# Row sums of the softmax taken by ScalarE's exponentials instead of a VectorE reduction, in four of six attentions

## The chip, the cores and the metric

The program runs on all 8 NeuronCores of one Trainium2 chip. Each core works on its own 4 of the 32 sequences and none waits for another. The metric is the device time of the slowest core in microseconds (us). Engines are called by their short names in the rows: PE is TensorE (PEld its weight loads), DVE is VectorE, ACT is ScalarE, POOL is GpSimd, SP is SyncE, which here only starts DMAs.

## The reference, cut to what matters

Four small transformer blocks follow each other on `x` of 32 sequences x 128 tokens x 256 features, everything in float32. They hold six attentions in all (numbered 0 to 5), each with 16 heads:

```
block 0: x1 = LN(x + att0(x, x, causal));  x2 = LN(x1 + att1(x1, context));  LN(x2 + relu-MLP(x2))
block 1: x1 = LN(x + att2(x, x, mask) Wo); x2 = LN(x1 + att3(x1, context) Wo); LN(x2 + gelu-MLP(x2))
block 2: LN(x + att4(x, context) Wo)       # 16 heads of 64 features
block 3: LN(x + att5(x, context) Wo)       # 16 heads of 16 features

att: scores = Q K^T / sqrt(dk) (+ mask);  p = exp(scores - rowmax);  out = (p / rowsum(p)) V
```

What the change is about is `rowsum(p)`: one sum over 128 keys for each query and head.

## The kernel before, in words

A core holds 4 sequences, called lanes 0 to 3, and takes each through the attentions one after the other; the lanes overlap, so that at any time several lanes stand at different attentions. The heads of one lane in one attention are split into 4 units of 4 heads; a unit's scores fill one PSUM bank of 128 queries x 512 columns (4 heads x 128 keys).

A unit of attentions 2 to 5 goes through these steps: PE computes the scores ("S"); DVE takes the row maxima ("max"); ACT writes the exponentials into an SBUF buffer `Pr`, one instruction for each of the 4 heads, with the negated maximum as bias ("exp"); DVE adds up the 512 columns to 4 sums and inverts them ("sums", a TENSOR_REDUCE at L1285 and a RECIPROCAL at L1291); POOL multiplies the probabilities by the inverse ("scale", L1459); PE transposes them ("TP", L679); ACT or DVE copies the transposed block from PSUM to SBUF (L1025 on ACT, L1091 on DVE); PE multiplies by V ("PV"); the result is copied (`OT`, `OnT`), goes through the output weights ("E3") and the layer normalisation ("LN" and "LN end" on DVE, "rstd" on POOL). In attentions 0 and 1 there is no "sums" and no "scale": a column of ones in V gives the sums in the PV product, and the division comes later. In attentions 0 and 2, whose mask is a square, DVE adds the mask and takes the maximum in one custom instruction for each head (L1273), and ACT's exponentials work in place in SBUF (L1008); in the others they read PSUM (L1016).

The engines run independent instruction streams and meet at semaphores. What each does in which order is written out by hand in a table of numbers, `PLACES`: for each engine and attention, a step's place for each of the four lanes; an engine takes its steps by rising place. A copy from PSUM that either engine can do stands in the table of the one that does it. Rings of buffers bound how far one step may run ahead: `psum` and `prec` hold the sums and their inverses of 4 units, `Pr` has 16 buffers, the 8 PSUM banks are shared by everything. DMAs matter little here: weights come in ahead of their use, mostly in the first 60 us.

The lines that the change touches are the ACT branch for "exp" and the DVE branch for "sums":

Of the kernel before, what the change touches and what calls it, by code (L numbers as in the profile page):

```python
# [14 lines left out]
ALU = mybir.AluOpType  # L15
# [7 lines left out]
P = 128  # L23
# [90 lines left out]
def wide(n):  # L114
# [36 lines left out]
    ),  # L151
    "ACT": (
# [149 lines left out]
def pick(engine, kinds):  # L302
    return [it for it in ORDER[engine] if it[0] in kinds]
# [1219 lines left out]
```

## Time and profile before

| what | value |
|---|---|
| device time, median of 3 runs | 301.08 us (300.91 to 301.77) |
| profiled execution, its own time | 304.08 us |
| its span (slowest core, core 1) | 302.4 us; the other cores 297.8 to 299.3 us |
| PE busy | 290.0 us (96%) |
| DVE busy | 239.2 us (79%) |
| ACT busy | 212.0 us (70%) |
| POOL busy | 132.8 us (44%) |
| granted TensorE clock | 0.994 to 0.998 on the eight cores |

A busy share is an average over the whole span; what counts is which engine is waited for in a stretch. The ends of matmuls are modelled, so that a PE shown as busy may still have room. The chain that ended last is followed back from the last instruction to what released each step.

### The profile page before, as it was taken

Reading aid. Unit: us, or ns where it says so; the run is one execution under the profiler, and the core shown is the slowest. Engines: PE = TensorE matmul, PEld = TensorE weight load, DVE = VectorE, ACT = ScalarE, POOL = GpSimd, SP = SyncE. Lnnn points to the kernel's source line nnn. Section 1 sums busy time; section 2 is a strip of 40 time slices with the busy share of each in tenths; the row PEclk is TensorE's granted clock in tenths of the full one; section 3 lists DMA queues with packets and bytes.
Section 4 is the critical chain, followed back from the end, with each engine's and each line's share of the span. In section 5 each row is a group of like instructions: output and inputs, shape, how many; then the busy total and the mean of one; then the engine's idle time right before and its main releaser. Section 6 shows DMA issues by size and latency. Waiting matters only on the chain.

```text
span 302.4 us, 8478 instructions; the slowest of 8 cores (297.8 to 302.4 us)
## 1 busy us (share of the span) xinstructions
PE 290.0 (96%) x2968; PEld 248.3 (82%) x2968; DVE 239.2 (79%) x776; ACT 212.0 (70%) x654; POOL 132.8 (44%) x204
## 2 busy tenths in 40 slices
PE   7999998999999999999999999999999999999992
PEld 3887786789867887788989899998888898779881
DVE  4499987788899999997867387797545689979786
ACT  1289998274899999997988584981246478457770
POOL 2110241126625676874538233771302514673772
PEclk9999999999999999999999999999999999999998
DMA  6999997000100000400001200000000000000001
GB/s 159 285 299 179 291 318 304 19 2 3 37 2 0 4 0 2 142 1 2 2 1 27 114 4 2 0 3 2 0 2 1 2 0 3 2 2 1 2 3 69
DMA packets 8826, 17.34 MB, mean 57 GB/s; under 512 B 848, under 2 KB 5712, under 8 KB 8144
## 3 DMA queue, kind: packets, MB, share of 16 engines
q1 hardware_dynamic: 8784, 16.80, 18.8%
q8 instruction: 24, 0.39, 0.5%
q14 instruction: 18, 0.15, 0.1%
HBM read 16.28 MB, written 0.52 MB: 56 GB/s over the span
## 4 chain that ended last, share of the span: by engine, by line
PE 89%; ACT 5%; issue 2%; DMA 2%; DVE 1%; POOLq 0%; SPq 0%; POOL 0%; ACTq 0%; DVEq 0%
PE bank L674 54%; PE bank L679 14%; PE bank L808 6%; PE bank L846 4%; PE bank L684 3%; ACT Pr L1008 3%; PE bank L790 3%; PE bank L870 2%; PE bank L835 2%; DMA W<-w_k 2%; ACT Pr L1025 1%; PE bank L821 1%; ACT Pr L1016 1%; DVE stats L1332 0%; DVE bank L1312 0%
## 5 line engine op out<-in xcount | busy, mean ns | idle before, releaser
L1016 ACT ACTIVATE Pr<-bank,nmax 128x128 f32<-128x128 f32 x256 | 71.2, 405 | 21.6 <-DVE nmax L1278 19.6
L1459 POOL TENSOR_TENSOR Pr<-Pr,prec 128x512 f32<-128x512 f32 x64 | 65.6, 1040 | 34.9 <-DVE prec L1291 34.3
L674 PE MATMUL bank<-XT,W 128*128 128x128 f32 x512 | 66.8, 283 | 2.1 <-DMA W<-w_k 0.9
L674 PEld LDWEIGHTS bank<-XT,W 128*128 128x128 f32 x512 | 62.5, 196 | 7.5 <-issue 4.5
L1278 DVE TENSOR_REDUCE nmax<-bank 128x4 f32<-128x512 f32 x64 | 40.8, 682 | 17.2 <-PE bank L821 8.3
L679 PE MATMUL bank<-C,Pr 128*128 128x128 f32 x384 | 53.1, 275 | 0.3 <-ACT Pr L1008 0.3
L1025 ACT ACTIVATE Pr<-bank 128x512 f32<-128x512 f32 x75 | 42.6, 620 | 12.1 <-PE bank L679 11.9
L679 PEld LDWEIGHTS bank<-C,Pr 128*128 128x128 f32 x384 | 43.7, 142 | 6.7 <-issue 3.7
L1431 POOL TENSOR_SCALAR rstd<-mv 128x1 f32<-128x1 f32 x32 | 6.1, 190 | 96.0 <-DVE mv L1337 95.6
L1285 DVE TENSOR_REDUCE psum<-Pr 128x4 f32<-128x512 f32 x64 | 43.1, 674 | 3.6 <-ACT Pr L1016 2.8
L1008 ACT ACTIVATE Pr<-Pr,nmax 128x128 f32<-128x128 f32 x128 | 40.7, 411 | 2.0 <-DVE nmax L1273 1.9
L674 PE MATMUL bank<-CT,W 128*128 128x128 f32 x192 | 24.3, 276 | 0.0
L674 PEld LDWEIGHTS bank<-CT,W 128*128 128x128 f32 x192 | 22.9, 192 | 1.0 <-issue 0.7
L808 PE MATMUL bank<-K,Q 32*128 32x256 f32 x320 | 22.9, 399 | 0.6 <-ACT Pr L1025 0.5
L674 PE MATMUL bank<-W,CT 128*128 128x512 f32 (+1 forms) x64 | 23.4, 491 | 0.0
L1435 POOL TENSOR_TENSOR rstd<-rstd,half 128x1 f32<-128x1 f32 x32 | 17.7, 552 | 2.7
L674 PE MATMUL bank<-W,H 128*128 128x256 f32 x80 | 18.7, 381 | 0.0
L808 PEld LDWEIGHTS bank<-K,Q 32*128 32x128 f32 x320 | 14.7, 184 | 4.6 <-issue 2.2
L1091 DVE COPY Pr<-bank 128x512 f32<-128x512 f32 x21 | 14.2, 682 | 3.5 <-PE bank L679 3.2
L1340 DVE SCALAR_TENSOR_TENSOR bank<-bank,mv,RV 128x256 f32<-128x256 f32 x32 | 15.8, 493 | 1.1
L933 ACT ACTIVATE XT<-bank 128x256 f32<-128x256 f32 x16 | 6.2, 390 | 14.8 <-PE bank L684 14.7
L674 PEld LDWEIGHTS bank<-W,H 128*128 128x128 f32 x80 | 14.7, 190 | 1.9 <-issue 0.2
(118 smaller groups left out, 485.9 us busy)
## 6 DMA issues: line engine op xcount, KB each, us to landing
RV<-row_vec SPq DMA_DIRECT2D x1, 2304.0 KB, 18.8
W<-w_k SPq DMA_DIRECT2D x5, 256.0 KB, 13.2
W<-w_q SPq DMA_DIRECT2D x5, 256.0 KB, 13.5
W<-w_v SPq DMA_DIRECT2D x5, 256.0 KB, 13.1
W<-w_f SPq DMA_DIRECT2D x1, 1024.0 KB, 14.5
W<-w_g SPq DMA_DIRECT2D x1, 1024.0 KB, 17.6
W<-w_k SPq DMA_DIRECT2D x1, 1024.0 KB, 21.0
W<-w_v SPq DMA_DIRECT2D x1, 1024.0 KB, 14.3
```

What stands on the lines that cost most here:

```text
L674: last = pe.matmul(dst, a, b, start=(k == 0), stop=(k == len(lhsTs) - 1))
L679: last = pe.transpose(dst[:, i * P:(i + 1) * P], src[:, i * P:(i + 1) * P], ident)
L808: last = pe.matmul(scores_of(u)[:, 2 * c * P:2 * (c + 1) * P], q[rows, c * P:(c + 1) * P], k2[rows, c, :, :], start=(c == 0), stop=(c == 1 ...
L1008: last = act.activation(p[:, i * P:(i + 1) * P], p[:, i * P:(i + 1) * P], ACT.Exp, bias=nm[:, i:i + 1], scale=-1.0)
L1016: last = act.activation(p[:, i * P:(i + 1) * P], scores_of(u)[:, i * P:(i + 1) * P], ACT.Exp, bias=nm[:, i:i + 1])
L1025: act.activation(p[:, :], tile_of(it)[:, :], ACT.Copy).then_inc(tile_act, 1)
L1091: dve.tensor_copy(p[:, :], tile_of(it)[:, :]).then_inc(tile_dve, 1)
L1278: dve.tensor_reduce(on_ring(nmax, "max", u)[:, :], scores_of(u)[:, :].rearrange("p (h t) -> p h t", t=P), AX_X, ALU.max, negate=True).then ...
L1285: dve.tensor_reduce(on_ring(psum, "sums", u)[:, :], Pr[P_HOME[("exp", u)]][:, :].rearrange("p (h t) -> p h t", t=P), AX_X, ALU.add).then_i ...
L1340: dve.scalar_tensor_tensor(out=y, in0=y, scalar=m[:, 0:1], in1=like(row(name + "g"), *key), op0=ALU.subtract, op1=ALU.mult).then_inc(centr ...
L1435: pool.tensor_tensor(r[:, :], r[:, :], half[:, :], ALU.pow).then_inc(rstd_done, 1)
L1459: pool.tensor_tensor(p, p, on_ring(prec, "sums", u)[:, :].unsqueeze(2).to_broadcast([P, UH, P]), ALU.mult).then_inc(p_scaled, 1)
```

## The change

In attentions 2 to 5 each of the four exponential instructions of a unit now also gives the sum of its own row, through the accumulator output of the instruction (`accum_out`), straight into one column of `psum`. VectorE's TENSOR_REDUCE over the unit is gone, with the semaphore between it and the reciprocal; the reciprocal itself stays on VectorE and now waits for the exponentials alone. `psum` has 8 buffers instead of 4, since ACT writes it ahead of DVE; a unit's exponentials wait until the reciprocal of the unit 8 earlier is done. Attentions 0 and 1 compute what they did.

The table `PLACES` is new throughout. Beside new places it moves copies between the two engines that read PSUM. Counted over the whole program, ACT does 52 of the 96 copies of transposed probabilities instead of 75, and DVE 44 instead of 21; 10 copies of `XT` (of 24 on ACT), 3 of `CT` and 5 of `OT` also go from ACT to DVE, while 2 of `OnT` and one of V go from DVE to ACT.

```diff
-         {"K": (313, 366, 428, 554), "max 0": (322, 386, 450, 574), "max 3": (326, 378, 458, 581),
-          "max 1": (329, 403, 446, 605), "sums 0": (339, 436, 475, 602), "max 2": (361, 389, 442, 611),
+         {"K": (304, 367, 422, 545), "max 2": (315, 377, 450, 565), "max 3": (319, 393, 441, 568),
+          "max 1": (324, 380, 468, 574), "max 0": (332, 407, 446, 589), "sums 2": (353, 432, 516, 603),
...
+    "summed": [it[1] for it in pick("ACT", {"exp"}) if att(it[1] // UNITS) not in NO_OUT_WEIGHT],
...
-        psum, prec = ring(4, "psum", [P, UH]), ring(4, "prec", [P, UH])
+        psum, prec = ring(8, "psum", [P, UH]), ring(4, "prec", [P, UH])
...
+                    sums = [None] * UH
+                    if u in AT["summed"]:
+                        j, total = AT["summed"][u], on_ring(psum, "summed", u)
+                        if j >= len(psum):
+                            act.wait_ge(p_inverted, done("sums", INDEX["summed"][j - len(psum)]))
+                        sums = [total[:, i:i + 1] for i in range(UH)]
...
                             last = act.activation(p[:, i * P:(i + 1) * P], p[:, i * P:(i + 1) * P], ACT.Exp,
-                                                  bias=nm[:, i:i + 1], scale=-1.0)
+                                                  bias=nm[:, i:i + 1], scale=-1.0, accum_out=sums[i])
...
                         last = act.activation(p[:, i * P:(i + 1) * P], scores_of(u)[:, i * P:(i + 1) * P], ACT.Exp,
-                                              bias=nm[:, i:i + 1])
+                                              bias=nm[:, i:i + 1], accum_out=sums[i])
...
                     dve.wait_ge(probs, done("exp", u))
-                    dve.tensor_reduce(on_ring(psum, "sums", u)[:, :],
-                                      Pr[P_HOME[("exp", u)]][:, :].rearrange("p (h t) -> p h t", t=P), AX_X,
-                                      ALU.add).then_inc(p_summed, 1)
-                    dve.wait_ge(p_summed, done("sums", u))
                     if i >= len(prec):
                         dve.wait_ge(p_scaled, done("scale", INDEX["sums"][i - len(prec)]))
-                    dve.reciprocal(on_ring(prec, "sums", u)[:, :], on_ring(psum, "sums", u)[:, :]).then_inc(p_inverted, 1)
+                    dve.reciprocal(on_ring(prec, "sums", u)[:, :], on_ring(psum, "summed", u)[:, :]).then_inc(p_inverted, 1)
```

The first place is ScalarE's stream at attention 2, lane 1. Before, from that lane's first exponentials (`Pr5`) on, with copies of transposed probabilities (L1025, into `Pr6` and others) among them:

```order
L1008 ACTIVATE Pr5<-Pr5,nmax4 128x128 x4
L963 ACTIVATE K0<-bank6,CB 128x128 x2
L1025 ACTIVATE Pr6<-bank3 128x512
L1025 ACTIVATE Pr10<-bank1 128x512
L1025 ACTIVATE Pr15<-bank2 128x512
L1008 ACTIVATE Pr2<-Pr2,nmax6 128x128 x4
L946 ACTIVATE X2<-bank0,rstd1 128x256
L1008 ACTIVATE Pr3<-Pr3,nmax7 128x128 x4
L998 ACTIVATE V16_1<-bank5 128x16x16
L929 ACTIVATE XT1<-bank2,beta_t 128x128 x2
L1025 ACTIVATE Pr0<-bank7 128x512
L1025 ACTIVATE Pr4<-bank1 128x512
```

And now, the same lane's four units (exponentials are L1017 here, the copies L1034):

```order
L1017 ACTIVATE Pr13,psum4<-Pr13,nmax5 128x128 x4
L1034 ACTIVATE Pr0<-bank6 128x512
L1034 ACTIVATE Pr6<-bank2 128x512
L1034 ACTIVATE Pr5<-bank7 128x512
L949 ACTIVATE X2<-bank0,rstd1 128x256
L1017 ACTIVATE Pr14,psum5<-Pr14,nmax6 128x128 x4
L932 ACTIVATE XT1<-bank3,beta_t 128x128 x2
L1017 ACTIVATE Pr7,psum6<-Pr7,nmax4 128x128 x4
L1017 ACTIVATE Pr8,psum7<-Pr8,nmax7 128x128 x4
```

The exponentials have a second output, and two of the five copies that stood among them are gone from here.

The second place is VectorE's stream at the last softmax of the program, attention 5, lane 3. Before, from the last maximum on:

```order
L1278 TENSOR_REDUCE nmax7<-bank5 128x4
L1285 TENSOR_REDUCE psum0<-Pr10 128x4
L1291 RECIPROCAL prec0<-psum0 128x4
L1105 COPY OnT0<-bank1 128x256
L1285 TENSOR_REDUCE psum1<-Pr2 128x4
L1291 RECIPROCAL prec1<-psum1 128x4
L1285 TENSOR_REDUCE psum2<-Pr1 128x4
L1291 RECIPROCAL prec2<-psum2 128x4
L1285 TENSOR_REDUCE psum3<-Pr4 128x4
L1291 RECIPROCAL prec3<-psum3 128x4
```

And now (L1287 is the maximum, L1296 the reciprocal, L1100 a copy of transposed probabilities):

```order
L1287 TENSOR_REDUCE nmax7<-bank7 128x4
L1296 RECIPROCAL prec0<-psum5 128x4
L1100 COPY Pr4<-bank6 128x512
L1244 TENSOR_TENSOR V2_0<-bank5,RV 128x8x2x16
L1317 TENSOR_TENSOR bank1<-bank1,X1 128x256
L1296 RECIPROCAL prec1<-psum4 128x4
L1296 RECIPROCAL prec2<-psum6 128x4
L1337 BN_STATS stats<-bank1 128x6
L1342 BN_AGGR mv0<-stats 128x2
L1345 SCALAR_TENSOR_TENSOR bank1<-bank1,mv0,RV 128x256
L1296 RECIPROCAL prec3<-psum7 128x4
```

The four reductions are gone, and a copy and the start of another lane's normalisation stand between the reciprocals.

The third place is the end of PE's stream. Before, the last transposes (L679), the PV products of lanes 2 and 3 (L846) and their output weights (L674):

```order
L679 MATMUL bank<-C,Pr 128x128 x8
L846 MATMUL bank<-Pr,V_0 32x128 x16
L846 MATMUL bank<-Pr,V_1 32x128 x16
L674 MATMUL bank<-W,OnT 128x256 x4
L422 UNCONDITIONAL_BRANCH
```

And now (L682, L849 and L677):

```order
L849 MATMUL bank<-Pr,V_0 32x128 x16
L682 MATMUL bank<-C,Pr 128x128 x8
L677 MATMUL bank<-W,OnT 128x256 x2
L849 MATMUL bank<-Pr,V_1 32x128 x16
L677 MATMUL bank<-W,OnT 128x256 x2
```

Lane 2 is finished before lane 3's PV product now, where both lanes' products stood side by side.

## Rows read from the trace of the kernel before

**Rows 1.** The page: span, busy time of the engines, chain by engine.
```profile
span 302.4 us, 8478 instructions; the slowest of 8 cores (297.8 to 302.4 us)
PE 290.0 (96%) x2968; PEld 248.3 (82%) x2968; DVE 239.2 (79%) x776; ACT 212.0 (70%) x654; POOL 132.8 (44%) x204
PE 89%; ACT 5%; issue 2%; DMA 2%; DVE 1%; POOLq 0%; SPq 0%; POOL 0%; ACTq 0%; DVEq 0%
```
**Rows 2.** Windows: length, PE, PEld, DVE, ACT, POOL busy, clock, DMA share, GB/s.
```profile
80.00:140.00 60.00, 58.07 (x632) 48.79 (x631) 56.96 (x227) 57.50 (x186) 38.09 (x52) 1.00 0.06 19
140.00:200.00 60.00, 60.00 (x569) 55.18 (x569) 44.18 (x115) 46.54 (x139) 29.44 (x40) 1.00 0.05 19
200.00:260.00 60.00, 60.00 (x639) 52.28 (x638) 42.13 (x89) 29.87 (x94) 18.32 (x26) 1.00 0.01 2
260.00:296.00 36.00, 35.96 (x394) 29.98 (x393) 30.23 (x71) 25.41 (x78) 23.36 (x30) 1.00 0.01 2
```
**Rows 3.** Chain by line, in 20 to 40, 80 to 140 and 140 to 200 us.
```profile
by line: PE bank L674 27.0%; ACT Pr L1008 25.6%; PE bank L679 19.1%; ACT Pr L1025 12.0%; PE bank L808 5.4%; issue 4.0%; ACT OT L1032 2.4%; PE bank L684 2.2%; ACT CT L939 1.3%; PE bank L821 1.1%; PE bank L745 0.3%; ACTq L1024 0.1%; ACTq L982 
by line: PE bank L674 42.5%; PE bank L679 20.5%; PE bank L808 11.0%; PE bank L846 6.9%; ACT Pr L1008 5.5%; PE bank L684 3.5%; issue 2.6%; PE bank L835 1.8%; ACT Pr L1025 1.8%; ACT Pr L1016 1.7%; ACT X L946 0.8%; PE bank L821 0.7%; ACT XT L9
by line: PE bank L674 71.1%; PE bank L679 10.3%; PE bank L790 6.6%; PE bank L846 5.1%; PE bank L808 3.6%; PE bank L684 2.7%; PE bank L821 0.7%
```
**Rows 4.** Groups by line: operation xcount, busy us, mean ns, idle before and releaser.
```profile
L1285 DVE TENSOR_REDUCE psum<-Pr 128x4 f32<-128x512 f32 x64 | 43.1, 674 | 3.6 <-ACT Pr L1016 2.8 <-ACT Pr L1008 0.5
L1025 ACT ACTIVATE Pr<-bank 128x512 f32<-128x512 f32 x75 | 42.6, 620 | 12.1 <-PE bank L679 11.9
L1091 DVE COPY Pr<-bank 128x512 f32<-128x512 f32 x21 | 14.2, 682 | 3.5 <-PE bank L679 3.2 <-issue 0.3
L933 ACT ACTIVATE XT<-bank 128x256 f32<-128x256 f32 x16 | 6.2, 390 | 14.8 <-PE bank L684 14.7
L1080 DVE COPY XT<-bank 128x256 f32<-128x256 f32 x8 | 3.4, 422 | 9.3 <-PE bank L684 9.2
L1032 ACT ACTIVATE OT<-bank 128x512 f32<-128x512 f32 x7 | 4.3, 608 | 0.0
```
**Rows 5.** The same groups in the stretch from 80 to 140 us alone.
```profile
L1016 ACT ACTIVATE Pr<-bank,nmax 128x128 f32<-128x128 f32 x62 | 17.9, 418 | 0.3 <-DVE nmax L1278 0.3
L1008 ACT ACTIVATE Pr<-Pr,nmax 128x128 f32<-128x128 f32 x52 | 16.8, 421 | 0.9 <-DVE nmax L1273 0.9
L1285 DVE TENSOR_REDUCE psum<-Pr 128x4 f32<-128x512 f32 x20 | 13.4, 672 | 0.0
```
**Rows 6.** Timeline of ACT: start, us, operation; a unit's exponentials and the next row.
```profile
90.86 1.13 ACT L1016 ACTIVATE Pr<-bank,nmax 128x128 f32<-128x128 f32 x4
91.86 0.66 ACT L929 ACTIVATE XT<-bank,beta_t 128x128 f32<-128x128 f32 x2
```
**Rows 7.** DVE's accumulator reads: the group, and three rows of its timeline.
```profile
L1273 DVE DVE_READ_ACCUMULATOR2_ANT nmax<- 128x1 f32 x128 | 10.7, 83 | 0.0
...
26.46 0.28 DVE L1273 CUSTOM_DVE_ANT_0 Pr<-bank,C 128x128 f32<-128x128 f32 x1
26.67 0.08 DVE L1273 DVE_READ_ACCUMULATOR2_ANT nmax<- 128x1 f32 x1
26.67 0.29 DVE L1273 CUSTOM_DVE_ANT_0 Pr<-bank,C 128x128 f32<-128x128 f32 x1
```
**Rows 8.** Waits: who waited for whom, us in total, times, longest.
```profile
POOL Pr L1459 <- DVE prec L1291: 34.3, 25, 6.3
```
**Rows 9.** Timeline of the last lane's softmax and of the end, by engine.
```profile
284.53 4.24 ACT L1016 ACTIVATE Pr<-bank,nmax 128x128 f32<-128x128 f32 x16 [1.64 <-DVE nmax L1278]
...
287.11 4.17 POOL L1459 TENSOR_TENSOR Pr<-Pr,prec 128x512 f32<-128x512 f32 x4 [2.21 <-DVE prec L1291]
...
294.82 1.99 PE L674 MATMUL bank<-W,OnT 128*128 128x256 f32 x8
...
297.54 0.42 DVE L1312 TENSOR_TENSOR bank<-bank,X 128x256 f32<-128x256 f32 x1
```

More of the change, by code:

```diff
@@ L183 @@
     "DVE": (
[36 rows of a table removed]
-         "LN end att": (1110, 1107, 1118, 1119)},
-        {"start steps": 0, "start scales": 19, "BT lnfb": 158, "start masks": 202, "BT ln1b": 257,
-         "start rows": 316},
[40 rows of a table added]
+        {"start steps": 0, "start scales": 21, "start masks": 128, "BT ln1b": 226, "BT lnfb": 281,
+         "start rows": 282},
     ),
     "POOL": (
-        {"q0": (10, 17, 44, 57), "seen0": (26, 114, 151, 205), "rstd att": (99, 134, 188, 221),
-         "seen1": (113, 160, 226, 254)},
-        {"token mask": (115, 161, 228, 256), "q0": (130, 194, 248, 293), "spread": (141, 198, 283, 297),
-         "rstd att": (251, 279, 359, 469), "add ff": (264, 302, 369, 483), "rstd ff": (289, 338, 400, 520)},
@@ L229 @@
-        {"scale 0": (343, 440, 497, 626), "scale 1": (377, 426, 515, 631), "scale 3": (382, 414, 507, 612),
-         "scale 2": (388, 445, 474, 623), "add att": (420, 410, 479, 617), "rstd att": (433, 493, 579, 678)},
-        {"spread": (404, 449, 568, 670), "add att": (457, 511, 686, 714), "scale 3": (524, 561, 662, 751),
-         "scale 0": (531, 575, 654, 777), "scale 1": (538, 556, 658, 716), "scale 2": (547, 572, 683, 746),
-         "rstd att": (595, 636, 733, 828), "add ff": (640, 674, 744, 874), "rstd ff": (666, 710, 797, 889)},
@@ L234 @@
-        {"scale 2": (757, 832, 870, 949), "scale 1": (760, 787, 878, 963), "scale 3": (764, 793, 890, 935),
-         "add att": (766, 784, 836, 1002), "scale 0": (780, 807, 926, 959), "rstd att": (882, 867, 970, 1022)},
-        {"spread": (770, 618, 987, 1026), "scale 3": (999, 914, 1048, 1069), "scale 0": (980, 917, 1056, 1086),
-         "scale 2": (1004, 921, 1053, 1074), "scale 1": (993, 957, 1043, 1079), "add att": (997, 1039, 1093, 1033),
-         "rstd att": (1106, 1096, 1114, 1117)},
+        {"q0": (10, 20, 39, 60), "seen0": (22, 119, 160, 223), "rstd att": (100, 150, 200, 249),
+         "seen1": (121, 169, 212, 276)},
@@ new lines @@
+        {"token mask": (124, 171, 224, 278), "q0": (135, 189, 256, 313), "spread": (144, 193, 266, 308),
+         "rstd att": (230, 302, 350, 466), "add ff": (241, 318, 364, 491), "rstd ff": (270, 339, 394, 512)},
+        {"scale 0": (372, 431, 518, 645), "scale 2": (376, 438, 524, 608), "scale 1": (381, 448, 504, 612),
+         "add att": (385, 401, 541, 656), "scale 3": (390, 443, 481, 601), "rstd att": (421, 486, 562, 673)},
+        {"spread": (424, 469, 549, 660), "add att": (475, 597, 631, 698), "scale 0": (509, 579, 664, 740),
+         "scale 3": (531, 566, 675, 761), "scale 1": (536, 575, 686, 747), "scale 2": (546, 591, 677, 735),
+         "rstd att": (585, 630, 726, 832), "add ff": (616, 683, 751, 845), "rstd ff": (650, 693, 779, 892)},
@@ new lines @@
+        {"scale 1": (756, 833, 903, 963), "scale 0": (759, 796, 880, 973), "scale 3": (773, 808, 881, 978),
+         "scale 2": (805, 799, 899, 966), "add att": (813, 802, 874, 988), "rstd att": (843, 870, 952, 1019)},
+        {"spread": (782, 750, 983, 1037), "add att": (897, 1029, 1100, 1075), "scale 2": (1010, 939, 1052, 1092),
+         "scale 3": (1008, 944, 1042, 1081), "scale 0": (1022, 946, 1048, 1086), "scale 1": (1015, 956, 1055, 1069),
+         "rstd att": (1104, 1096, 1113, 1117)},
@@ L494, in build @@
                                                          sem("seen1_done"), sem("diag_done"))
-        p_summed, p_inverted, p_scaled = sem("p_summed"), sem("p_inverted"), sem("p_scaled")
+        p_inverted, p_scaled = sem("p_inverted"), sem("p_scaled")
         def weight(name, k, a, b):
```

185 rows, old and new, of the table PLACES are left out of this document.

## The prediction, made before the changed kernel ran

> **What bounds the kernel now.** I read the page first: PE is busy for 96% of the span and carries 89% of the chain that ended last, ACT 5%, DVE 1% [rows 1]. So a change to ACT and DVE can win only where PE stands in their wake. The windows say where that can be: from 80 to 140 us ACT is busy for 57.50 of 60 us and DVE for 56.96, both nearly full; from 140 us on both have room (46.54 and 44.18 of 60, then less) and PE has none [rows 2]. The chain says the same. In 20 to 40 us it runs through ACT for 25.6 + 12.0 + 2.4 + 1.3 = 41% of the time, about 8 us; in 80 to 140 us through ACT's lines for 5.5 + 1.8 + 1.7 + 0.8 = 9.8%, 5.9 us; in 140 to 200 us every part shown is PE [rows 3]. The reductions that go away start only in the second of these stretches. So the prediction is about 80 to 140 us and about the end of the program. In that stretch ACT's idle time was 60 - 57.5 = 2.5 us, of which 1.2 us went to waiting for maxima from DVE [rows 5]; ACT was full rather than starved.
>
> **What is removed.** 64 reductions of 674 ns, 43.1 us of DVE [rows 4]. Twenty of them, 13.4 us, lie in 80 to 140 us [rows 5]; the other 44 lie where PE covers them. The reciprocal stays.
>
> **What is added.** 256 accumulator results on ACT, 4 for each of 64 units. The trace of before has none on ACT, so I bound the cost x of one from both sides. Nothing, as the lower end: DVE's accumulator read has a row of its own of 83 ns, but in the timeline it starts with the next operation (26.67 us both) and so costs nothing there [rows 7]. For the upper end I take ACT's own rows: a copy of 512 columns takes 620 ns and one of 256 columns 390 ns [rows 4], so 256 columns cost 230 ns and an instruction without columns about 160 ns. A unit's four exponentials span 1.13 us but the next row starts after 1.00 us, so one takes 0.25 us of ACT and overlaps the next by 0.13 us [rows 6]. If a read must wait for its exponential to end and has the full fixed part, x = 0.13 + 0.16 = 0.29 us; if it takes the fixed part alone, 0.16; if it overlaps like the rest, 0.03. I take x = 0.083, the row of the nearest kind of instruction [rows 7], which lies between 0.03 and 0.16: 256 x 0.083 = 21 us on ACT over the program. Both ends, 0 and 0.29, stay for the range.
>
> The Trainium skill (ScalarE: Activation LUTs, section What ACT_TABLE_LOAD costs) gives about 93 ns for each further one-column pointer operand of an ACTIVATE and about 93 ns as the overlap of back-to-back ones. The overlap of 0.13 us measured here [rows 6] is somewhat more, and decides. An accumulator output is not such an operand; as an estimate by that page x would be 0.093, and the time 0.6 us later than the sum below.
>
> **What is moved.** Over the program 23 copies of probabilities go from ACT (42.6 / 75 = 0.57 us each) to DVE (14.2 / 21 = 0.68 us each), with 10 XT copies (0.39 on ACT, 0.42 on DVE) and 5 OT copies (0.61 on ACT) [rows 4]. ACT is relieved of about 13 + 4 + 3 = 20 us, which is what the accumulators put on it at x = 0.083 (21 us): over the whole program ACT stays as it was, and DVE ends some 20 us lighter.
>
> **The sum for 80 to 140 us.** By the table about 10 probability copies and 2 OT copies of this stretch change over. ACT: -10 x 0.57 - 2 x 0.61 = -6.9 us, and 20 units x 4 x 0.083 = +6.6 us; net -0.3. DVE: -13.4 + 12 x 0.68 = -5.2 us. If ACT alone sets the pace the stretch shortens by 0.3 us; if the two share it, by half of 5.5, 2.7 us. The chain there names ACT and not DVE [rows 3], yet some of ACT's idle time is DVE's doing [rows 5], and its exponentials now stand among fewer copies. I take the middle, -1.5 us.
>
> **The rest at about zero, and what covers it.** From 140 us on 44 units bring 44 x 4 x 0.083 = 14.6 us to ACT, against 13 probability copies and more taken away, 7 us and up: some 5 us in 155 us, where ACT had 13 us idle in each 60 at its fullest [rows 2]; PE's own work covers it. Without that cover it would cost those 5 us. The reciprocal now waits for the exponentials alone, so that a unit's inverse is ready 0.67 - 4 x 0.083 = 0.34 us sooner; POOL waits 34.3 us for inverses in all [rows 8], but PE has other work meanwhile. The new wait of the exponentials, for the reciprocal 8 units back, has 4 units more of slack than the ring of inverses behind it, and I cost it at nothing; were it to hold, the copies queued behind on ACT and the transposes' PSUM banks would wait too.
>
> At the end two things meet. PE's last two output products end at 296.81 us, but lane 3's is added only at 297.54, behind lane 2's normalisation [rows 9]; in the new order lane 2 is done earlier, which can give back 0.7 us. Against it, POOL's four scalings started 2.6 us after the first exponential and took 4.17 us [rows 9]; the first unit scaled is now the second one computed, so it starts after 2 x (1.0 + 0.33) us and a reciprocal, about 3.0 us, and an addition of 0.73 us stands among them: up to 1.2 us later. Between -0.7 and +1.2 I put 0.
>
> The profile's own execution goes from 304.08 to about 302.6 us. It stands 3.0 us above the median of the runs, 1.7 of that outside the span; the same 1.5 us off the median 301.08 gives **299.6 us**.
>
> **The rivals.**
> 1. *ACT becomes the bound.* Place: 80 to 140 us. At x = 0.16 the accumulators bring 12.8 us there against 6.9 removed: +5.9, of which ACT's idle 2.5 us can take part, so +3.4 and a time of 304.5 us. At x = 0.29 it is +16.3 - 2.5 = 14 us, 315 us. The same middle of the two limits as above decides at x = 0.11: there ACT is +1.9 and half the common load -1.6. For it speaks that ACT is the engine in the chain and was full; against it the 20 us of copies taken off ACT and DVE's free read-outs.
> 2. *No change.* PE is 89% of the chain, the sums sat in the cover of PE nearly everywhere, and in the full stretch ACT's load is the same within 0.3 us: then DVE's relief buys nothing and the time stays at 301 us, within 0.9 us (0.3%, about what a measurement of this kernel can tell from no change).
> 3. *A larger gain.* If x is near 0, ACT loses 6.9 us and DVE 5.2 us in the full stretch, and the chain's 5.9 us of ACT there could nearly all go: about 296 us. The new table could do as much in 20 to 40 us, where ACT holds 8 us of the chain [rows 3] and no step is changed; it could lose there as well, and I expect no sign.
>
> **How the numbers follow.** Forecast, a time of 298.0 to 300.1 us: 40%. Larger gain, below 298: 12%. No change, 300.2 to 302.0: 20%. ACT the bound or a loss by the new order, above 302: 28%. So faster 52%, same 20%, slower 28%. The range from 295.5 to 304.5 us leaves out the end of the larger gain (x = 0 and a better start together, 5%) and of ACT as the bound (x above 0.16, 12%).
>
> **What the changed profile would show.** Right: no TENSOR_REDUCE into `psum`; a unit's four exponentials that take about 1.33 us instead of 1.00; DVE about 20 us lighter and ACT within 5 us of 212; in the stretch that was full, DVE clearly below ACT; ACT's share of the chain between 80 and 140 us down. Wrong: a unit at 1.6 us or more, ACT 40 us heavier, and stretches after 80 us in which the chain runs through exponentials and PE shows gaps; or, the other way, a unit that still takes 1.0 us. Were the gain found before 80 us or only at the end, the time might fit while my reason would not.

## The result, and the profile after

The changed kernel takes 304.23 us (median of 20 runs, 303.32 to 306.96) against 301.07 us of the kernel before beside it. The ratio is 1.0098, 95% interval 1.0082 to 1.0114: about 1% slower, where 0.5% faster was forecast. The time lies inside the range, just short of its upper end of 304.5 us. A few executions of the runs below, in which one half of the chip ran longer at a lower clock, count in their medians but not in their ratios.

The page of the changed kernel, span, busy times and chain, answers to [rows 1]:

```profile
span 301.8 us, 8681 instructions; the slowest of 8 cores (300.3 to 301.8 us)
PE 288.6 (96%) x2968; PEld 246.4 (82%) x2968; DVE 217.6 (72%) x750; ACT 217.6 (72%) x872; POOL 132.3 (44%) x204
PE 77%; DVE 10%; ACT 7%; issue 3%; DMA 2%; POOLq 0%; SPq 0%; POOL 0%; DVEq 0%; ACTq 0%
```

DVE is 21.6 us lighter and ACT 5.6 us heavier, nearly as forecast. Yet PE's share of the chain fell from 89% to 77%, and DVE's rose from 1% to 10%. The span of the slowest core seems no longer than before only because one core of the kernel before stood out (302.4 us, where the median of its cores is 298.6 us); the median of the cores is now 300.9 us, 2.3 us more.

The groups of the operations that the change is about (columns as in [rows 4]):

```profile
L1025 ACT ACTIVATE Pr<-bank,nmax 128x128 f32<-128x128 f32 x256 | 85.0, 400 | 18.5 <-DVE nmax L1287 15.4 <-DVE prec L1296 2.9
L1025 ACT ACTIVATION_READ_ACCUMULATOR Pr<-bank,nmax 128x1 f32 x192 | 46.5, 242 | 0.0
L1034 ACT ACTIVATE Pr<-bank 128x512 f32<-128x512 f32 x52 | 30.3, 606 | 4.9 <-PE bank L682 4.8
L1100 DVE COPY Pr<-bank 128x512 f32<-128x512 f32 x44 | 29.3, 681 | 5.1 <-PE bank L682 4.9
L1017 ACT ACTIVATION_READ_ACCUMULATOR Pr<-Pr,nmax 128x1 f32 x64 | 12.8, 200 | 0.0
```

The sum of each exponential is a row of its own on ACT, 192 + 64 = 256 of them, of 242 and 200 ns. What one costs is seen in the timeline (start, duration; the first exponentials of attention 5, lane 2, core 5):

```profile
272.19 0.37 ACT L1025 ACTIVATE Pr<-bank,nmax 128x128 f32<-128x128 f32 x1 [2.91 <-DVE prec L1296]
272.45 0.19 ACT L1025 ACTIVATION_READ_ACCUMULATOR Pr<-bank,nmax 128x1 f32 x1
272.55 0.36 ACT L1025 ACTIVATE Pr<-bank,nmax 128x128 f32<-128x128 f32 x1
272.79 0.20 ACT L1025 ACTIVATION_READ_ACCUMULATOR Pr<-bank,nmax 128x1 f32 x1
272.89 0.36 ACT L1025 ACTIVATE Pr<-bank,nmax 128x128 f32<-128x128 f32 x1
...
277.68 0.71 ACT L966 ACTIVATE K<-bank,CB 128x128 f32<-128x128 f32 x2
```

Exponentials follow each other after 0.34 us (272.55 to 272.89), where the step was 0.25 us [rows 6]: the read starts before its exponential's row ends and overlaps the next one, so it costs 0.09 us, not its 0.2. The 16 exponentials of the lane hold ACT for 277.68 - 272.19 = 5.5 us. Before, such a run took 4.24 us to the end of its last exponential [rows 9], so about 4.1 us less the overlap with what follows: 16 reads make 1.4 us.

The windows of the slowest core, from 20 us on (columns as in [rows 2], to which the last four answer), and below them the first stretch of the kernel before:

```profile
20.00:80.00 60.00, 57.27 (x628) 48.45 (x628) 54.42 (x198) 45.25 (x142) 17.38 (x38) 1.00 0.51 153
80.00:140.00 60.00, 58.35 (x624) 49.41 (x620) 52.95 (x237) 58.08 (x257) 38.67 (x56) 1.00 0.08 23
140.00:200.00 60.00, 59.69 (x572) 54.94 (x571) 31.51 (x79) 48.69 (x196) 27.40 (x37) 1.00 0.06 20
200.00:260.00 60.00, 60.00 (x624) 51.60 (x623) 33.95 (x77) 31.50 (x135) 19.07 (x27) 1.00 0.01 1
260.00:296.00 36.00, 34.90 (x392) 28.51 (x391) 28.47 (x71) 25.44 (x124) 24.57 (x31) 1.00 0.01 2
```
```profile
20.00:80.00 60.00, 57.80 (x621) 48.55 (x620) 50.52 (x204) 45.39 (x141) 18.08 (x39) 1.00 0.53 156
```

PE is busier than before between 80 and 140 us (58.35 against 58.07) and less busy before 80 us and after 260 us (57.27 against 57.80, 34.90 against 35.96). The chain by line, in 20 to 40, 80 to 140 and 260 to 296 us:

```profile
by line: DVE Pr L1282 31.6%; PE bank L677 12.7%; issue 8.8%; PE bank L682 8.4%; PE bank L838 5.1%; DVE Pr L1100 4.4%; DVE nmax L1282 4.3%; PE bank L687 4.2%; DVE OT L1107 3.0%; DVE K L1179 2.6%; DVE bank L1307 2.5%; DVE length_mask L1261 2.
by line: PE bank L677 43.4%; PE bank L682 15.8%; PE bank L811 8.0%; ACT Pr L1017 7.4%; PE bank L849 6.9%; DVE Pr L1282 4.3%; PE bank L687 3.4%; issue 2.6%; DVE OT L1107 1.0%; DVE Pr L1100 0.9%; ACT XT L932 0.9%; DVE bank L1307 0.8%; ACT OT 
by line: ACT Pr L1025 26.4%; PE bank L677 25.5%; PE bank L682 19.8%; PE bank L811 6.4%; PE bank L849 5.7%; issue 5.2%; PE bank L873 5.2%; DVE nmax L1287 3.9%; ACT OnT L1048 1.1%; PE bank L687 1.0%; DVE prec L1296 0.3%; DVEq L1295 0.2%; DVEq
```

The last stretch of the kernel before, by line:

```profile
by line: PE bank L674 53.6%; PE bank L679 23.5%; PE bank L846 10.5%; PE bank L808 6.0%; PE bank L870 5.2%; PE bank L684 1.3%; DVE bank L1312 1.2%; issue 0.2%
```

In 20 to 40 us the chain has gone from ACT (41%, [rows 3]) to DVE, whose line L1282 alone has 31.6%, the mask-and-maximum instruction. In 260 to 296 us the summed exponentials (L1025) hold the largest share of the chain, 26.4%, where no exponential stood in it before.

Busy time says little where PE's ends are modelled, so I also count PE's **lost time**: from the start of each group of matmuls to the start of the next, less what the group's matmuls need at the usual pace of their shape (the lower quartile over all groups of that shape, 0.11 us for 128x128 float32, 0.215 for 128x256). The same 2968 matmuls need 273.4 us in every kernel; the rest of a span is lost. Medians over the eight cores, in us:

| kernel | 0–20 | 20–80 | 80–140 | 140–240 | 240–290 | 290–end | all |
|---|---|---|---|---|---|---|---|
| before | 3.89 | 4.55 | 6.81 | 2.36 | 1.76 | 5.83 | 25.3 |
| changed | 4.28 | 5.37 | 6.26 | 2.28 | 3.13 | 6.15 | 27.6 |
| changed, run again | 4.46 | 5.69 | 6.29 | 2.30 | 3.18 | 6.19 | 28.1 |

Two runs of one kernel differ by up to 0.3 us before 80 us and by 0.05 us after; over all kernels shown below, the stretch from 20 to 80 us is 4.6 in the old order and 5.4 to 6.0 in the new. So 0.4 + 0.8 = 1.2 us are lost ahead of 80 us, 0.55 us won between 80 and 140 us, and 1.4 us lost from 240 to 290 us. The first is in stretches where no exponential gives a sum (on core 5 the first read starts at 80.55 us): it is the new order's alone. With 0.3 us more behind 290 us this is about 2.3 us of the 2.95 us that the ratio says; the rest, in the slowest core and outside the spans, is not told apart.

The last scores (lane 3 in attention 5) and the last output on core 5 show the same, the changed kernel first:

```profile
280.83 1.15 PE L811 MATMUL bank<-K,Q 32*128 32x256 f32 x16
...
297.61 1.06 DVE L1353 SCALAR_TENSOR_TENSOR X<-bank,rstd,RV 128x256 f32<-128x256 f32 x2
```
```profile
278.91 1.15 PE L808 MATMUL bank<-K,Q 32*128 32x256 f32 x16
...
295.54 1.06 DVE L1348 SCALAR_TENSOR_TENSOR X<-bank,rstd,RV 128x256 f32<-128x256 f32 x2
```

As many matmuls, 2768, stand ahead of these scores in both kernels. They start 1.9 us later, and from there to the start of the last operation it takes 16.8 us (before 16.6): the very end is as long as it was.

### The profile page after: what moved, and what is told of

The parts are those of the page before. It is cut to its first block, busy times and chain, and to the rows that moved or that the text cites. A ratio compares the mean times of both kernels' runs of the same rounds, so it can differ in the third digit from the quotient of the medians.

```text
span 301.8 us, 8681 instructions; the slowest of 8 cores (300.3 to 301.8 us)
## 1 busy us (share of the span) xinstructions
PE 288.6 (96%) x2968; PEld 246.4 (82%) x2968; DVE 217.6 (72%) x750; ACT 217.6 (72%) x872; POOL 132.3 (44%) x204
## 4 chain that ended last, share of the span: by engine, by line
PE 77%; DVE 10%; ACT 7%; issue 3%; DMA 2%; POOLq 0%; SPq 0%; POOL 0%; DVEq 0%; ACTq 0%
PE bank L677 46%; PE bank L682 12%; PE bank L811 5%; DVE Pr L1282 4%; ACT Pr L1025 4%; PE bank L849 3%; PE bank L793 3%; PE bank L687 3%; PE bank L873 2%; PE bank L838 2%; DMA W<-w_k 2%; ACT Pr L1017 1%; DVE nmax L1287 1%; DVE K L1179 1%; DVE nmax L1282 1%
## 5 line engine op out<-in xcount | busy, mean ns | idle before, releaser
L1025 ACT ACTIVATE Pr<-bank,nmax 128x128 f32<-128x128 f32 x256 | 85.0, 400 | 18.5 <-DVE nmax L1287 15.4
L677 PE MATMUL bank<-XT,W 128*128 128x128 f32 x512 | 63.6, 277 | 1.5 <-ACT XT L932 0.6
L677 PEld LDWEIGHTS bank<-XT,W 128*128 128x128 f32 x512 | 60.2, 192 | 4.7 <-issue 3.1
L1287 DVE TENSOR_REDUCE nmax<-bank 128x4 f32<-128x512 f32 x64 | 41.7, 680 | 25.5 <-PE bank L793 16.2
L682 PE MATMUL bank<-C,Pr 128*128 128x128 f32 x384 | 53.1, 275 | 1.1 <-ACT Pr L1025 0.4
L682 PEld LDWEIGHTS bank<-C,Pr 128*128 128x128 f32 x384 | 43.6, 141 | 6.9 <-issue 2.7
L1025 ACT ACTIVATION_READ_ACCUMULATOR Pr<-bank,nmax 128x1 f32 x192 | 46.5, 242 | 0.0
L1017 ACT ACTIVATE Pr<-Pr,nmax 128x128 f32<-128x128 f32 x128 | 44.7, 401 | 0.1
L1034 ACT ACTIVATE Pr<-bank 128x512 f32<-128x512 f32 x52 | 30.3, 606 | 4.9 <-PE bank L682 4.8
L1100 DVE COPY Pr<-bank 128x512 f32<-128x512 f32 x44 | 29.3, 681 | 5.1 <-PE bank L682 4.9
L677 PE MATMUL bank<-CT,W 128*128 128x128 f32 x192 | 24.1, 277 | 0.0
L677 PE MATMUL bank<-W,CT 128*128 128x512 f32 (+1 forms) x64 | 23.8, 494 | 0.3 <-ACT Pr L1025 0.3
L677 PEld LDWEIGHTS bank<-CT,W 128*128 128x128 f32 x192 | 22.8, 192 | 1.2 <-issue 0.7
L1059 ACT ACTIVATE H<-bank,CB 128x128 f32<-128x128 f32 x40 | 11.7, 373 | 11.8 <-PE bank L677 11.8
L677 PE MATMUL bank<-W,H 128*128 128x256 f32 x80 | 18.7, 381 | 0.0
L677 PEld LDWEIGHTS bank<-W,H 128*128 128x128 f32 x80 | 14.7, 190 | 2.3 <-issue 0.5
```

Of the source, the lines that this page charges most:

```text
L677: last = pe.matmul(dst, a, b, start=(k == 0), stop=(k == len(lhsTs) - 1))
L682: last = pe.transpose(dst[:, i * P:(i + 1) * P], src[:, i * P:(i + 1) * P], ident)
L1017: last = act.activation(p[:, i * P:(i + 1) * P], p[:, i * P:(i + 1) * P], ACT.Exp, bias=nm[:, i:i + 1], scale=-1.0, accum_out=sums[i])
L1025: last = act.activation(p[:, i * P:(i + 1) * P], scores_of(u)[:, i * P:(i + 1) * P], ACT.Exp, bias=nm[:, i:i + 1], accum_out=sums[i])
L1034: act.activation(p[:, :], tile_of(it)[:, :], ACT.Copy).then_inc(tile_act, 1)
L1100: dve.tensor_copy(p[:, :], tile_of(it)[:, :]).then_inc(tile_dve, 1)
```

## The experiments

**The two halves apart.** The new table with VectorE's sums as before, and the old table with ScalarE's sums:

```diff
-  PLACES = {old}; sums: exp with accum_out        # e2_sums_alone
+  PLACES = {new}; sums: tensor_reduce on VectorE  # e1_order_alone
```

> The new table of places with VectorE's sums as before. Theory A (the order itself costs time, above all in the first 80 us, where no exponential is summed yet): the start lags by about 1.2 us of PE's work at 80 us as in the changed kernel, and the time is at or above that of the changed kernel, 304 to 308 us, since VectorE keeps the copies that the table gave it and gets 43 us of reductions back. Theory B (the accumulator reads on ScalarE are what costs, and the order is harmless): 300 to 303 us, and the end of the program as short as before.

> The old table with the sums from ScalarE. Theory B (the reads cost): ScalarE, 57.5 of 60 us busy from 80 to 140 us before, gets 80 reads of 0.09 us there, 7 us, of which 2.5 fit into its idle time, and the last lane's 16 exponentials grow by 1.4 us: 304 to 307 us. Theory A (the order costs): VectorE is 43 us lighter, ScalarE's reads hide, 299 to 302 us.

Measured: the new order alone 330.27 us (ratio 1.0949, 1.091 to 1.0987), the sums alone 311.97 us (1.034, 1.0312 to 1.0367). Their windows from 80 to 140 us, the order alone first:

```profile
80.00:140.00 60.00, 51.89 (x507) 42.91 (x507) 56.14 (x206) 45.05 (x145) 33.93 (x49) 0.97 0.08 23
```
```profile
80.00:140.00 60.00, 53.74 (x559) 43.90 (x561) 40.17 (x183) 59.54 (x252) 35.88 (x48) 1.00 0.06 19
```

With the copies on DVE and the sums there too, DVE is full (56.14 of 60) and PE falls to 51.89; with the sums on ACT in the old order ACT is full (59.54) and PE at 53.74. Each half is a loss, and a larger one than either theory had room for (304 to 308 us and 304 to 307 us); together they take back 7 us of the 10 that the sums alone cost, not all.

**The ring and the reciprocals.** ACT's 2.91 us of idle ahead of lane 2's exponentials are put down to `prec`, which looked like the wait for the ring of sums.

```diff
-        psum, prec = ring(8, "psum", [P, UH]), ring(4, "prec", [P, UH])
+        psum, prec = ring(16, "psum", [P, UH]), ring(4, "prec", [P, UH])   # e3_ring16
...
-         "sums 0": (1020, ...), "sums 1": (1007, ...), "sums 3": (1004, ...)
+         "sums 0": (988, ...), "sums 1": (982, ...), "sums 3": (994, ...)  # e4, with their scalings
```

> The changed kernel with 16 buffers of sums instead of 8, so that no exponential waits for a reciprocal 8 units back. Theory C (that wait, 2.9 us of ScalarE at 270 us, is what makes the last two lanes late): 0.5 to 1.5 us faster than the changed kernel, about 303 us. Rival: the scalings wait for the same late reciprocals, so the end is no earlier and the time stays within 0.5 us of 304.2.

> The changed kernel with three of the four reciprocals of attention 5, lane 0, moved ahead of the two copies of lane 3's wide context and of lane 2's maxima on VectorE, and their scalings on GpSimd with them. Theory C: ScalarE no longer waits 2.9 us at 270 us and GpSimd no longer 6 us; 1 to 2 us faster than the changed kernel, 302.2 to 303.2 us. Rival (only the length of the last lane's exponentials counts): within 0.5 us of 304.2.

Measured: 303.5 us (1.0071, 1.0045 to 1.0098) and 304.47 us (1.0099, 1.0071 to 1.0127); neither stands apart from the changed kernel. With 16 buffers the wait is the same to the digit:

```profile
272.08 0.37 ACT L1025 ACTIVATE Pr<-bank,nmax 128x128 f32<-128x128 f32 x1 [2.91 <-DVE prec L1296]
```

The median core's span is no shorter either (301.2 us over the executions of e3, 301.1 over those of the changed kernel), so that the 303.5 us, though within what theory C named, do not speak for it. It is not the ring. The next DVE operation to end after the maxima is a reciprocal, and the profile names the last to come; e13 below shows what is waited for.

**Sums given back to VectorE** in the new order, for some units (lanes and attentions by the predicate):

```diff
-    "summed": [... if att(it[1] // UNITS) not in NO_OUT_WEIGHT]
+    "summed": [... if SUMMED_BY_ACT(it[1])]   # e5: a != 5; e6: a in (2, 3)
+    # e7: not (a == 5 and lane in (2, 3));  e8: a in (4, 5); the others by tensor_reduce
```

> The changed kernel, with the sums of attention 5 on VectorE again (reduction and reciprocal at the place of the reciprocal). Theory D (the reads lengthen ScalarE's run of 16 exponentials of each lane of attention 5 from 4.2 to 5.5 us, and from 270 us on these runs are the chain): the 1.3 us for each of the last two lanes come back less what VectorE's reductions cost, 301.5 to 303 us. Rival (VectorE, 28.5 of 36 us busy there, takes 10.8 us more and is now the late one; or the loss lies before 240 us): 304 us or more.

> The changed kernel, with ScalarE's sums in attentions 2 and 3 alone, those of 4 and 5 on VectorE again. Theory D: as with attention 5 alone or up to 0.5 us better, since ScalarE (17.4 of 20 us from 180 to 200 us) is lighter there too: 301 to 303 us. Rival as before: 304 us or more.

> The changed kernel, with the sums of the last two lanes of attention 5 alone on VectorE again (8 units, 5.4 us on VectorE, 32 reads or 2.8 us off ScalarE). Theory D: 301.5 to 303 us, the best of these; the last two runs of 16 exponentials 4.2 us again instead of 5.5. Rival (the late reciprocals and the order of VectorE's steps hold the end, not the reads): within 0.5 us of 304.2.

> The changed kernel, with the sums of attentions 2 and 3 on VectorE again, those of 4 and 5 on ScalarE. In the full stretch from 80 to 140 us VectorE (53 of 60 us busy) gets 13 us back and is over full, ScalarE loses 7 us. If the sums by ScalarE are worth something in that stretch, as the order now stands: 309 to 316 us. If they are worth nothing there: 303 to 305 us.

Measured: attention 5 by VectorE 310.68 us (1.0307, 1.0272 to 1.0341); 4 and 5 310.93 (1.0315, 1.0288 to 1.0343); the last two lanes 307.14 (1.0217, 1.0178 to 1.0256); 2 and 3 321.37 (1.0674, 1.0647 to 1.07). Every one is slower than the changed kernel, and 307.14 and 321.37 us lie beyond every case that was named. This fits a DVE without room for the sums beside the copies, but no run shows apart what each of them waits for. It does not yet say what the reads cost.

**Orders joined.** The old order up to place 310 (e9), the old order from place 910 on with VectorE's sums in attention 5 (e10), both (e11), and the old end with ScalarE's sums (e12):

```diff
-  steps of each engine by new place
+  e9: steps with old place < 310 by old place, then the others by new place
+  e10, e12: steps with new place < 910 by new place, then the others by old place; e11: both
```

> The changed kernel, but everything that stood ahead of about 80 us in the order of before (places below 310: attentions 0 and 1, before the first summed exponential) is done in that old order, and only then the new order goes on. Theory S (the new order loses about 1 us before 80 us, where no sum is moved: VectorE is busy there for 54.4 us of 60 against 50.5): 302.5 to 303.5 us against 304.2 of the changed kernel. Theory E (the loss lies in attention 5 alone, after 240 us): 304.2 us as the changed kernel. Theory J (the order is a whole, and a join of two orders costs more than the parts differ): above 305 us.

> The changed kernel up to about 235 us (places below 910), then the order of before for what is left, and in attention 5 the sums by VectorE's reduction as before. Theory E (the new order with ScalarE's sums gains 1 to 2 us between 80 and 240 us and loses 1.5 to 3 us in attention 5): the loss goes, 301 to 302.5 us. Theory S: the start's 1 us stays, so the time is not below 301.5 us, and if the start were all of the loss it would stay at 304. Theory J: above 305 us.

> Both joins: the order of before ahead of about 80 us and from about 235 us on, with VectorE's sums in attention 5; the new order with ScalarE's sums for attentions 2, 3 and 4 between them. If theories S and E both hold, and the predicted gain of the stretch that was full (1 to 2 us) is real: 299.3 to 300.5 us, below the kernel before (301.1). If the middle gains nothing: 301 us. Theory J: above 305 us.

> As the kernel with the old end (places from 910 on in the order of before), but with ScalarE's sums in attention 5 too. If what is lost in attention 5 is the reads on ScalarE (16 us of PE's cover gone: 64 reads of 0.09 us, 5.8 us, on an engine that has more copies in the old order): 304 us or more, above the kernel with the old end and VectorE's sums by 2 us or more. If it is the new order of that stretch (copies that stand ahead of reciprocals on VectorE): 301 to 302.5 us, the same as with VectorE's sums.

Measured: 307.5 us (1.0203, 1.0176 to 1.023), 307.97 (1.0202, 1.0167 to 1.0236), 310.24 (1.0296, 1.026 to 1.0332), 308.99 (1.0263, 1.0214 to 1.0312). All four are over 305 us. For e9 to e11 only a costly join was to put them there; e12 stands 1.0 us above e10, with overlapping intervals, which fits neither of its two cases in full. So the joins seem to cost more than the parts differ, these runs could not tell where the loss lies, and the idea of mending the kernel this way fell.

**The wait of lane 2, and the reads left out.** e13 swaps two maxima. e14 and e15 leave accumulator outputs out: those sums are not computed, and the reciprocals invert older ones.

```diff
-         "max 1": (954, 911, 1001, 1056), "max 3": (972, 927, 1003, 1060)
+         "max 1": (954, 911, 1003, 1056), "max 3": (972, 927, 1001, 1060)   # e13
...
-                        sums = [total[:, i:i + 1] for i in range(UH)]
+                        if att(u // UNITS) != 5:                           # e14
+                        if j < len(psum):                                  # e15
+                            sums = [total[:, i:i + 1] for i in range(UH)]
```

> The changed kernel with VectorE's first three maxima of attention 5, lane 2 in the order 3, 2, 1 instead of 1, 2, 3; ScalarE's exponentials begin with unit 3. Theory W (the wait of 2.9 us of lane 2's first exponential is for its maximum, the third in VectorE's order, and holds PE 0.6 us later on): the wait is 1.2 us shorter, PE's gap of 0.43 us behind ScalarE near 278 us goes, and the time is 0.4 to 0.8 us below the changed kernel's of the same call. Theory R (ScalarE's reads in attention 5 are the loss, whatever the order) and the ring theory: the exponentials start no sooner or it buys nothing, within 0.3 us of the changed kernel.

> The changed kernel without the accumulator output in attention 5: its 64 exponentials give no sums there, and the reciprocals invert sums left by earlier units, so that part of the computation is left out; order and waits are unchanged. Theory R (reads of 0.09 us on ScalarE, 1.4 us for the 16 exponentials of a lane, are what attention 5 loses): 1.0 to 2.0 us below the changed kernel of the same call. Theory W (the loss is the order of waits there): within 0.4 us of it.

> The changed kernel with accumulator outputs in the first 8 units alone; the other 56 units' reciprocals invert old sums, so their sums are left out. This is the change at a cost of nearly 0 for a read. If the prediction's terms are right in size, ScalarE loses 20 us over the program and 6.6 us between 80 and 140 us, and half of that or more goes from the time: 298 to 301 us, below the kernel before. If the new order alone makes the time whatever ScalarE does: 303 to 304 us, as the changed kernel.

> The changed kernel once more, as the measure for the other runs of this call: 303.5 to 304.8 us.

Measured beside each other: e13 303.95 us (1.0081, 1.0055 to 1.0108), e14 302.57 (1.0035, 1.0014 to 1.0056), e15 302.56 (1.0034, 1.001 to 1.0059), the changed kernel 304.51 (1.011, 1.0079 to 1.0141). PE's lost time:

| kernel | 0–20 | 20–80 | 80–140 | 140–240 | 240–290 | 290–end |
|---|---|---|---|---|---|---|
| e13, maxima swapped | 4.28 | 5.82 | 6.38 | 2.31 | 2.81 | 6.18 |
| e14, no reads in attention 5 | 4.28 | 5.54 | 6.30 | 2.29 | 2.07 | 6.15 |
| e15, reads in 8 units alone | 4.28 | 5.97 | 6.22 | 1.71 | 2.06 | 6.00 |

On core 5 lane 2's first maxima, exponential and the PE gap behind them, of the changed kernel and then of e13:

```profile
270.19 1.89 DVE L1287 TENSOR_REDUCE nmax<-bank 128x4 f32<-128x512 f32 x3 [0.38 <-PE bank L811]
...
277.93 1.09 PE L682 MATMUL bank<-C,Pr 128*128 128x128 f32 x8 [0.42 <-ACT Pr L1025]
```
```profile
270.83 1.89 DVE L1287 TENSOR_REDUCE nmax<-bank 128x4 f32<-128x512 f32 x3 [0.46 <-PE bank L811]
...
271.64 0.37 ACT L1025 ACTIVATE Pr<-bank,nmax 128x128 f32<-128x128 f32 x1 [1.80 <-DVE nmax L1287]
```

In the changed kernel ACT starts 2.0 us after the three maxima began (272.19), which is when the third is done, and it begins with that unit. With the third first it starts after 0.8 us, and PE's gap of 0.42 us is gone from the timeline. Lost time from 240 to 290 us falls by 0.3 us; the time by 0.6, with overlapping intervals. So the wait is for the order of the maxima, and it is a small part.

The reads are the larger part: without them in attention 5 its two last lanes run as before,

```profile
271.79 4.25 ACT L1026 ACTIVATE Pr<-bank,nmax 128x128 f32<-128x128 f32 x16 [3.28 <-DVE prec L1297]
...
281.89 4.25 ACT L1026 ACTIVATE Pr<-bank,nmax 128x128 f32<-128x128 f32 x16 [0.87 <-DVE nmax L1288]
```

the chain from 260 to 296 us no longer runs through the exponentials,

```profile
by line: PE bank L677 48.8%; PE bank L682 25.1%; PE bank L849 11.0%; PE bank L811 6.2%; PE bank L873 5.2%; PE bank L687 1.6%; DVE bank L1318 1.2%; DVE stats L1338 1.2%; ACT OnT L1049 1.1%; issue 0.4%
```

lost time from 240 to 290 us falls by 3.18 - 2.07 = 1.1 us, and the time by 1.9 us. Leaving out nearly all reads (e15) does not lower the time of the slowest core any further, but the reads of attentions 2 to 4 are not free: lost time from 140 to 240 us falls from 2.29 to 1.71 us. The span of the median core, which scatters less than the time, shows it too. Over the executions that count in the ratios it is 301.4 us for the changed kernel, 300.0 for e14, 299.4 for e15 and 298.8 for the kernel before beside them: 1.4 us for the reads of attention 5, about 0.6 us for nearly all the others, and 0.6 us that stay.

At a price of almost nothing per read, where the forecast's terms asked for 298 to 301 us, the new order is still 0.34% (0.10 to 0.59%) above the kernel before. That expectation failed clearly.

**The old order again.** e17 is the kernel with the old table and ScalarE's sums (e2), with e15's edit: no reductions on VectorE and reads in 8 units alone, so that the other sums are left out. e18 has the old table and ScalarE's sums in attentions 4 and 5, VectorE's in 2 and 3.

```diff
-                        sums = [total[:, i:i + 1] for i in range(UH)]
+                        if j < len(psum):                                  # e17, on the old table
+                            sums = [total[:, i:i + 1] for i in range(UH)]
...
+    "summed": units with a in (4, 5)                                       # e18, on the old table
```

> The order of before, without VectorE's reductions and with accumulator outputs in the first 8 units alone; the other 56 reciprocals invert old sums, so those sums are left out. This is what taking the sums off VectorE is worth by itself, at a cost of nearly 0 for ScalarE. By the prediction's middle of the two limits (ScalarE unchanged, VectorE 13.4 us lighter between 80 and 140 us) up to half of it, less what PE's cover leaves: 296 to 299.5 us. Rival (VectorE's reductions stood in cover everywhere, and the loss of the old order with ScalarE's sums was reads alone): 300.5 to 301.5 us, as before.

> The order of before, with ScalarE's sums in attentions 4 and 5 alone (32 units, from about 185 us on); attentions 2 and 3 keep VectorE's reduction. If the prediction was right that reads cost nothing behind 140 us where ScalarE has idle time: 300.5 to 301.5 us, as the kernel before. If they lengthen each lane's softmax (16 exponentials by 1.4 us) ahead of the scalings and transposes, as in attention 5 of the changed kernel: 302.5 to 304.5 us.

Measured: e17 303.5 us (1.0066, 1.0038 to 1.0094), e18 304.83 us (1.0108, 1.0067 to 1.0149). Lost time, beside the sums alone:

| kernel | 0–20 | 20–80 | 80–140 | 140–240 | 240–290 | 290–end |
|---|---|---|---|---|---|---|
| e2, all reads | 3.92 | 4.56 | 12.32 | 4.03 | 3.06 | 7.64 |
| e17, reads in 8 units | 3.73 | 4.56 | 9.15 | 1.92 | 1.64 | 6.04 |
| e18, reads in attentions 4, 5 | 3.84 | 4.56 | 6.77 | 3.35 | 3.69 | 6.49 |

e17 did what neither theory expected: it took 43 us off DVE and came out slower. The loss is all in 80 to 140 us, where the 8 units with reads lie. Two copies on ACT, the same steps in both kernels (core 5), before and then e17:

```profile
80.97 0.60 ACT L1025 ACTIVATE Pr<-bank 128x512 f32<-128x512 f32 x1
...
108.97 0.58 ACT L1032 ACTIVATE OT<-bank 128x512 f32<-128x512 f32 x1
```
```profile
80.44 0.60 ACT L1033 ACTIVATE Pr<-bank 128x512 f32<-128x512 f32 x1
...
111.03 0.58 ACT L1040 ACTIVATE OT<-bank 128x512 f32<-128x512 f32 x1
```

ACT goes from 0.53 us ahead to 2.06 us behind, 2.6 us for 32 reads, 0.08 each (it has no idle time from 81 to 105 us in either kernel), and PE loses 9.15 - 6.81 = 2.3 us. DVE's busy time in the same 60 us fell meanwhile:

```profile
80.00:140.00 60.00, 56.35 (x598) 46.66 (x597) 41.95 (x199) 57.70 (x207) 36.62 (x50) 1.00 0.06 19
```

41.95 us, against 56.96 [rows 2], and nothing came back for it. In the old order ACT, and not DVE, sets the pace of this stretch.

e18 puts the reads where ACT had 13 us and more idle in each 60 [rows 2]. Its 128 reads make 128 x 0.09 = 11.5 us, and PE loses 1.0 + 1.9 + 0.7 = 3.6 us more than before from 140 us on, in gaps behind ACT such as these (core 5):

```profile
192.90 3.72 PE L681 MATMUL bank<-W,H 128*128 128x256 f32 x16 [0.38 <-ACT H L1063]
254.88 1.08 PE L877 MATMUL bank<-Pr,V 128*32 128x128 f32 x32 [0.50 <-ACT Pr L1038]
...
287.83 0.66 PE L686 MATMUL bank<-C,Pr 128*128 128x128 f32 x4 [0.27 <-ACT Pr L1029]
```

The reads are what these stretches lose: e17, which has the same order and the same waits for the ring but no read from 140 us on, loses 1.92 + 1.64 + 6.04 = 9.6 us there, no more than the kernel before (9.95). The time of e18, 304.83 us, lies just above the 302.5 to 304.5 us that were named for this case. So about a third of what is put on an ACT that is idle a fifth of the time or more comes out in the time. No run that does the whole work beats the kernel before; e3 and e13 come nearest (303.5 and 303.95 us).

## Why the prediction was wrong, point by point

- **The price of a read: right, partly by luck.** Taken 0.083 us, measured 0.09. A unit of four takes 4 x 0.34 = 1.36 us (forecast 1.33). The figure was VectorE's read, which turned out to be another kind of thing (last section); the bounds around it held. The Trainium skill (ScalarE: Activation LUTs, section What ACT_TABLE_LOAD costs) gives about 93 ns for each further one-column pointer operand. The prediction's estimate of 0.093 worked out from it lies closer still; no run here shows that an accumulator output costs this for the same reason.
- **The loads: nearly right.** DVE 21.6 us lighter (forecast 20); ACT 217.6, 5.6 us above 212 where "within 5" was said.
- **80 to 140 us, -1.5 us: right in sign, too large by three.** Lost time fell by 0.55 us. The mis-sized step is "I take the middle" between ACT alone and both engines sharing: e17 shows DVE's relief worth nothing there in the old order. ACT alone, the lower of the two limits, gave -0.3. ACT's share of the chain there went down only a little: over all its lines, also those cut off in the rows above, 9.7% after 10.7%, while DVE, which had none, holds 10.1% (core 5). What paces the new order in that stretch stays open, since ACT 4 us lighter (e15) changed nothing.
- **"From 140 us on at about zero", covered by PE: this step failed, and with it the sign.** It read cover from busy shares of 60 us. In attention 5 a lane's 16 exponentials stand in one run ahead of its scalings, transposes and the next copies, and each read lengthens that run: from about 4.1 to 5.5 us. Without those reads 1.1 us of lost time and 1.9 us of time go (e14), and without the others another 0.6 us of lost time between 140 and 240 us (e15). The prediction itself put the price without cover at about 5 us for all this part; e18 shows the same failure in the old order, 3.6 us of lost time for 11.5 us of reads.
- **20 to 80 us, "I expect no sign": a term left unsized.** The new order loses 1.2 us ahead of 80 us (1.2 to 1.8 us over the runs in the tables), where it does the same work. e1, the new order without ScalarE's sums, loses about 1.8 us there by the same count, so it is the order. The chain there went from ACT to DVE, whose busy time rose from 50.52 to 54.42 us on the slowest cores and from 52.2 to 54.9 in the median core. No run isolates which of the moved steps does it; e9 was to, and the join hid it.
- **The ring wait at nothing: held** (e3). **The end at 0: held as a number**, 16.8 against 16.6 us on core 5. It is a balance: without the reads of attention 5 that end takes 16.4 us (e14), so the reads cost 0.4 us which the rest gives back in part. The two terms of the prediction, -0.7 and up to +1.2, were not measured apart.
- **The rivals.** The result is in the class "ACT the bound or a loss by the new order", but not as rival 1 had it: its place was 80 to 140 us from x = 0.11 on, and the loss came at x = 0.09 from behind 140 us, attention 5 above all, and from the start. Rival 1 does describe the old order (e2: 5.5 us lost in its place). Rival 3's 296 us at x near 0 fell with e15.

The sum of lost time: 1.2 (start, forecast 0) - 0.55 (80 to 140 us, forecast -1.5) - 0.1 (to 240 us) + 1.4 (to 290 us) + 0.3 (end; forecast 0 each) = about 2.3 us. Of it 1.1 + 0.6 = 1.7 us are the reads behind 140 us; the rest is the order, which loses at the start somewhat more than it gains later.

## What to carry to other kernels

Work moved off an engine that is full pays only if that engine, not its full neighbour, sets the pace: take the work away by itself, at no price, before reckoning with half of it. Here idle time of 20% or more over a long stretch was no cover for an instruction that is lengthened inside a run of many on the path from scores to product; count the run, not the share. And a table of places fitted to one set of durations is one piece: its halves and its joins each cost more here than the change itself.

## What the runs showed of the hardware

The accumulator output of an exponential shows as an instruction of its own on ACT, of 200 ns (source in SBUF) or 242 ns (source in PSUM), yet lengthens the stream by only 0.09 us (0.25 to 0.34 us from one exponential to the next, source in PSUM; in e17, source in SBUF, 2.6 us for 32): its row overlaps both neighbours. VectorE's read of an accumulator, 83 ns and hidden [rows 7], was near in number and not in kind: in those rows it costs nothing, this one its 0.09 us each time.
